# VectorE instead of ScalarE for the first four copies of transposed embeddings, and the embedding weights' split behind them

## The chip, the cores and the metric

One Trainium2 chip, all 8 of its cores, one program on each. The metric is the device time in microseconds (us) of the slowest core; lower is better. Cores 0 to 3 lie on one die, cores 4 to 7 on the other.

## What is computed

A one-layer tower on 16 sequences of 128 tokens, width 256. Cut to what matters here:

```python
h = tok_ref(x, head_emb, head_w, tail_emb0, tail_lin0, ...)   # adaptive input embedding: rows gathered from 4 tables, each times its own weight
h = h + attn_ref(layernorm(h), Wq, bq, Wk, bk, Wv, bv)        # Nystrom attention, 16 heads, 128 landmarks, 6 steps of an iterative inverse
h = h + ffn_ref(layernorm(h), w1, conv_w, conv_b, w2)         # quantized linear, depthwise convolution, silu, quantized linear
```

The attention's iterative inverse divides by a maximum taken over all 16 sequences and 16 heads of the softmax `kernel_2`. So every core computes embedding, layer norm, Q, K and the scores of all 16 sequences, and the rest only for its own two.

## The kernel before, in words

Each core writes its own instruction stream for each engine, and every dependence is a semaphore written out by hand. Each engine works strictly in the order of its list, so the order of the lists is what sets the order of the work.

The sequences go in 8 pairs (`PAIR` = 2, pair p, part 0 or 1, so sequence n = 2p + part). For a sequence n:

- GpSimd (POOL) issues two indirect gathers, `gather_heads(n)` (L478, 256 values per token into `space`) and `gather_tails(n)` (L484, 64 values into `tails`), in the order heads 0, tails 0, heads 1, and so on, in the loop at L501. Between them, at places named by `POWER_AFTER` (L91), it computes `power(p)`, the inverse square root of pair p's layer norm (L498): `power(0)` stands between heads 4 and tails 4, `power(1)` between heads 6 and tails 6. `power(p)` waits for `var_ready`.
- VectorE (DVE) spreads the tail rows into four masked slots: `place(n)` (L423), for n below 6; GpSimd does it for the later ones.
- TensorE (PE) transposes the 512 embedding columns: step `T` (L556, four 128x128 products into one PSUM bank).
- A copy takes the bank to SBUF. For the first two pairs (`PLAIN` = 2) it is one plain f32 copy of 128x512 into `embT_plain` (a part of `G`), by ScalarE (ACT), `embT_round` (L867). From pair 2 on ScalarE writes a rounded upper part and VectorE the rest (L1108), and products use three terms of split values.
- TensorE multiplies by the embedding weights: step `H` (L572 for pairs 0 and 1, eight f32 passes of 128x256; L575 from pair 2 on).
- VectorE takes the layer norm: `ln_stats` (L1068), `ln_variance` (L1077, L1080), GpSimd `power`, then `ln_norm` (L1089) writes `xhat`.
- TensorE transposes `xhat` (step `X`, L585), a copy takes it out (ScalarE, L879 for pairs 0 and 1), and TensorE computes `K` and `Q` (L595 for pairs 0 and 1). VectorE copies them with the bias (L1122, L1116).
- Then the scores (L628), the row maxima on VectorE (L1139), the exponentials on ScalarE (L893) and the column sums (L639), a unit of 8 heads at a time, 32 units.

TensorE's order at the start is written out in `FIRST_STEPS` (L83): T00, H00, T10, H10, T01, H01, T11, X0, H11, K0, T02, Q0, X1, T12, S0, H02, ... (here T10 is part 1 of pair 0, T01 part 0 of pair 1). Ahead of each of the first three `H` steps stand two f32 products that only keep TensorE running (L538).

The embedding weights `w_whole` come by DMA from SyncE (SP). ScalarE rounds them into `w_parts[0]` (L902, `round_weights(0)`), and VectorE writes what is left over into `w_parts[1]` (L435, `split_weights(0)`, 128x1024) and zeroes a corner of it (L1059). Only step H02 and later ones read these (L567). SyncE loads the K weights behind the landing of tails 3 (L444), the Q weights and their bias behind tails 4 (L447), the V weights behind tails 5 (L450).

VectorE's list around the change, before: place 0, split 0, memset, place 1, place 2, stats(0,0), stats(0,1), variance 0, place 3, norm 0, place 4, stats(1,0), stats(1,1), variance 1, place 5, the K copy of pair 0, norm 1, the Q copy of pair 0. ScalarE's list, before: round 0, T00, T10, T01, T11, X0, round 1, T02, X1, T12, round 2, exponentials.

Of the kernel before, what the change touches and what calls it, by code (L numbers as in the profile page):

```python
# [17 lines left out]
F32 = mybir.dt.float32  # L18
# [26 lines left out]
LOW_ROWS = slice(TAIL_W, 2 * TAIL_W)  # L45
# [5 lines left out]
PAIR = 2  # L51
# [61 lines left out]
def lm_tower(nc, tok, head_emb, tail_emb, wcat, wq, wk, wv, bq, bk, bv,  # L113
             w1, w2, conv_w, conv_b, out):
    with ExitStack() as ctx:
        def sb(name, shape, dt=F32):
            return ctx.enter_context(nc.sbuf_tensor(name, shape, dt))

        def sem(name):
            return ctx.enter_context(nc.semaphore(name))  # L120
# [8 lines left out]
        w_parts = [sb(f"w_part{x}", [128, WCH, D], F32R) for x in range(2)]  # L129
# [113 lines left out]
        w_split = sem("w_split")  # L243
        w_split_last = sem("w_split_last")
        w_low_zeroed = sem("w_low_zeroed")
# [10 lines left out]
        embT_ready = sem("embT_ready")  # L256
        embT_rounded = sem("embT_rounded")
        embT_copied = sem("embT_copied")
# [83 lines left out]
        def bank_of(step):  # L342
            return bank_at(USES.index(step))[1]
# [5 lines left out]
        def h_of(p, i):  # L349

            return sc[:, 2 + i, 0:D] if p == 0 else pair1[:, 0, i * D:(i + 1) * D]
# [7 lines left out]
        def w_pieces(w):  # L359

            return w[:, 0:4, :], w[:, WQ_AT:WK_AT, :], w[:, WK_AT:WCH, :]

        def emb_chunks(x, step):

            _, part, p = step
            upper, lower = (t[:, :, part * L:(part + 1) * L] for t in embT[p % 2])
            ps = bank_of(step).rearrange("p (c t) -> p c t", c=4)
            if x == 0:
                return [(embT_plain[p][:, :, part * L:(part + 1) * L] if p < PLAIN else upper, ps)]
            return [(lower[:, 0:3, :], upper[:, 0:3, :], ps[:, 0:3, :]), (upper[LOW_ROWS, 3, :], upper[LOW_ROWS, 3, :], ps[LOW_ROWS, 3, :])]  # L370
# [49 lines left out]
        def place(queue, engine, n):  # L420

            queue.wait_ge(tails_loaded[n], 16)
            engine.tensor_tensor(emb[:, n, HEAD_W:ROW].rearrange("p (t f e) -> p t f e", t=SLOTS, f=FOLD),  # L423
                                 tails[:, n, :].rearrange("p (f e) -> p f e", f=FOLD).unsqueeze(1).to_broadcast([128, SLOTS, FOLD, LAST_W]),
                                 masks[:, n, :, :].unsqueeze(3).to_broadcast([128, SLOTS, FOLD, LAST_W]), ALU.mult).then_inc(tails_placed[n], 1)
# [6 lines left out]
        def split_weights(queue, engine, x):  # L432

            queue.wait_ge(w_rounded, x + 1)
            engine.tensor_tensor(w_pieces(w_parts[1])[x], w_pieces(w_whole)[x], w_pieces(w_parts[0])[x].bitcast(F32),  # L435
                                 ALU.subtract).then_inc(w_split if x < 2 else w_split_last, 1)
# [419 lines left out]
        def _(sc_eng):  # L856
            act_e = sc_eng

            def embT_round(step):

                _, part, p = step
                act_e.wait_ge(embT_ready, 2 * p + part + 1)
                if p >= PLAIN + 2:

                    act_e.wait_ge(h_ready, PAIR * (p - 2) + part + 1)
                for dst, src in emb_chunks(0, step):
                    ins = act_e.activation(dst, src, ACT.Copy)  # L867
                ins.then_inc(embT_copied if p < PLAIN else embT_rounded, 1)
# [28 lines left out]
            def round_weights(x):  # L897

                act_e.wait_ge(*((wa_loaded, 16) if x == 0 else (wq_loaded, 32) if x == 1 else (wv_loaded, 32)))
                if x == 2:  # L900
                    act_e.wait_ge(wk_loaded, 32)
                act_e.activation(w_pieces(w_parts[0])[x], w_pieces(w_whole)[x], ACT.Copy).then_inc(w_rounded, 1)  # L902

            round_weights(0)
            embT_round(("T", 0, 0))
            embT_round(("T", 1, 0))
            embT_round(("T", 0, 1))
            embT_round(("T", 1, 1))
            x_round(("X", 0, 0))
            round_weights(1)  # L910
            embT_round(("T", 0, 2))
# [99 lines left out]
        def _(dve):  # L1011
# [26 lines left out]
            for k in range(FOLD):  # L1038
                ins = dve.scalar_tensor_tensor(out=masks[:, :, 2:4, k], in0=rest_f[:, :].unsqueeze(2).to_broadcast([128, NB, 2]), scalar=float(k),
                                               in1=in2_f[:, :].unsqueeze(2).to_broadcast([128, NB, 2]), op0=ALU.is_equal, op1=ALU.mult)  # L1040
# [7 lines left out]
            for a in range(2):  # L1048
                ins = dve.tensor_reduce(parity[:, a:a + 1], ident[:, :].rearrange("p (g a d) -> p a g d", a=2, d=HD)[:, a], AX.XY, ALU.add)
# [4 lines left out]
            dve.wait_ge(parity_ready, 1)  # L1054
            dve.wait_ge(masks_ready, 1)
            place(dve, dve, 0)
            split_weights(dve, dve, 0)
            dve.wait_ge(w_split, 1)
            dve.memset(w_parts[1][LOW_ROWS, 3, :].bitcast(F32), 0.0).then_inc(w_low_zeroed, 1)  # L1059
            place(dve, dve, 1)  # L1060

            def ln_stats(p, i):

                dve.wait_ge(h_ready, PAIR * p + (i + 1 if p == 0 else PAIR))
                if p > 0 and i == 0:

                    dve.wait_ge(var_ready, p)
                dve.bn_stats(stats[:, i, :], h_of(p, i)).then_inc(ln_steps, 1)  # L1068
# [13 lines left out]
            def ln_norm(p):  # L1082

                dve.wait_ge(rstd_ready, p + 1)
                if p > 0:

                    dve.wait_ge(xT_ready, p)
                for i in range(PAIR):
                    ins = dve.tensor_scalar(xhat[:, i, :], h_of(p, i), mv[:, i, 0:1], rstd[:, 1, i:i + 1], ALU.subtract, ALU.mult)  # L1089
                ins.then_inc(xhat_ready, 1)  # L1090

            def h_copy():

                for o in range(OWN):
                    dve.tensor_copy(h_own[:, o, :], h_of(OWN_PAIR, o)).then_inc(h_copied, 1)
# [68 lines left out]
            def st_copy(k):  # L1164
                o, q = OWN_GROUPS[k]
                dve.wait_ge(st_ready, k + 1)
                dve.tensor_copy(stv[:, o, GH * q:GH * (q + 1), 0:L], one2[:, :].rearrange("p (i l) -> p i l", i=GH)).then_inc(st_copied, 1)

            place(dve, dve, 2)
            ln_stats(0, 0)  # L1170
            ln_stats(0, 1)
            ln_variance(0)
            place(dve, dve, 3)
            ln_norm(0)
            place(dve, dve, 4)
            ln_stats(1, 0)
            ln_stats(1, 1)
# [27 lines left out]
            for at in range(FIRST_SLOT, NUNITS):  # L1205
                recip(at - 1)
                p = pair_at(at, STATS_AT)
# [4 lines left out]
                p = pair_at(at, Q_COPY_AT)  # L1212
                if p is not None and p < NPAIRS - 1:
                    run_front(("Q", 0, p))
                p = pair_at(at, NORM_AT)
# [4 lines left out]
                p = pair_at(at, LOWER_AT[1])  # L1220
# [7 lines left out]
                p = pair_at(at, K_COPY_AT)  # L1228
# [9 lines left out]
                p = pair_at(at, LOWER_AT[0])  # L1238
                if p is not None:
                    run_front(("T", 0, p))  # L1240
                p = pair_at(at, X_LOWER_AT)
# [198 lines left out]
            for b in range(OWN):  # L1440
                f = b - 1
                ff = f >= 0
                for it in range(IT):
# [41 lines left out]
                    if not ff and it == IT - 1:  # L1485
                        for o in range(OWN):
                            add_y(o)
                        for c in range(HC // 2):
                            for k in range(3):
                                ins = dve.tensor_scalar(taps[:, c, k, :], ident[:, :], cw_sb[:, c, k:k + 1], None, ALU.mult)  # L1490
# [13 lines left out]
            for c in range(HC // 2, HC):  # L1504
                dve.wait_ge(conv_begun, c - HC // 2 + 1)
                ins = dve.scalar_tensor_tensor(out=act[:, c, :], in0=hid[:, c, 0:L], scalar=cw_sb[:, c, 0:1], in1=act[:, c, :],
                                               op0=ALU.mult, op1=ALU.add)
# [55 lines left out]
```

## Time and profile before

| | us |
|---|---|
| median of 3 runs | 269.85 (269.58 to 279.43) |
| the profiled execution: its own time | 269.65 |
| the profiled execution: span of the slowest core (core 1) | 267.8 |
| busy in that span: TensorE products | 249.2 (93%) |
| busy: TensorE weight loads | 211.8 (79%) |
| busy: VectorE | 196.4 (73%) |
| busy: ScalarE | 171.1 (64%) |
| busy: GpSimd | 60.4 (23%) |

The profile is of one execution, in which each core has a trace of its own. Times in it count from the first instruction of that core. A span is from a core's first to its last instruction; the execution's own time has 1.85 us more than the longest span. In rows, an engine's idle time just before an instruction stands in brackets with what ended it. "issue" means that nothing in the profile explains the wait, "remote" that the last thing waited for came from something that the profile doesn't tie to an instruction. Matmul ends are modelled, so the start of the instruction that waits for a product is the better sign of when it was done.

### The profile page before, as it was taken

Reading aid. Unit: us, or ns where it says so; the run is one execution under the profiler, and the core shown is the slowest. Engines: PE = TensorE matmul, PEld = TensorE weight load, DVE = VectorE, ACT = ScalarE, POOL = GpSimd, SP = SyncE. Lnnn points to the kernel's source line nnn. Section 1 sums busy time; section 2 is a strip of 40 time slices with the busy share of each in tenths; the row PEclk is TensorE's granted clock in tenths of the full one; section 3 lists DMA queues with packets and bytes.
Section 4 is the critical chain, followed back from the end, with each engine's and each line's share of the span. In section 5 each row is a group of like instructions: output and inputs, shape, how many; then the busy total and the mean of one; then the engine's idle time right before and its main releaser. Section 6 shows DMA issues by size and latency. Waiting matters only on the chain.

```text
span 267.8 us, 6456 instructions; the slowest of 8 cores (261.4 to 267.8 us)
## 1 busy us (share of the span) xinstructions
PE 249.2 (93%) x2467; PEld 211.8 (79%) x2467; DVE 196.4 (73%) x442; ACT 171.1 (64%) x659; POOL 60.4 (23%) x79
## 2 busy tenths in 40 slices
PE   8769898999899999998899999999999999999894
PEld 8657786777687787776677699999859999995792
DVE  6613899776879777897688587999847698673775
ACT  3002486787997959979998866666635667663050
POOL 6736778787101010115400000000000000000000
PEclk9989999999999999999999999999999999999999
DMA  3010400000000000000000530000000000000000
GB/s 80 4 41 8 101 4 6 3 5 3 4 0 4 2 0 4 0 2 1 2 2 0 197 122 2 0 2 0 2 0 2 2 1 2 0 2 20 2 1 20
DMA packets 5118, 4.38 MB, mean 16 GB/s; under 512 B 1980, under 2 KB 4832, under 8 KB 5088
## 3 DMA queue, kind: packets, MB, share of 16 engines
q1 hardware_dynamic: 3808, 3.83, 4.9%
q0 software_dynamic: 1280, 0.15, 0.5%
q8 instruction: 19, 0.31, 0.4%
q14 instruction: 11, 0.09, 0.1%
HBM read 6.19 MB, written 0.26 MB: 24 GB/s over the span
## 4 chain that ended last, share of the span: by engine, by line
PE 72%; DVE 9%; ACT 9%; issue 4%; another core or an unknown queue 4%; DMA 1%; SPq 0%; DVEq 0%
PE sc L731 13%; PE sc L725 13%; PE sc L628 9%; PE pair L575 6%; PE one L639 5%; ACT e_buf L893 4%; PE pair L598 4%; PE pair L666 3%; PE sc L743 3%; DMA E<-in_wcat 1%; PE sc L750 1%; PE pair L572 1%; DVE nmax L1139 1%; PE pair L595 1%
## 5 line engine op out<-in xcount | busy, mean ns | idle before, releaser
L893 ACT ACTIVATE e_buf<-sc,nmax 128x128 f32<-128x128 f32 x224 | 79.1, 408 | 3.9 <-DVE nmax L1139 3.5
L893 ACT ACTIVATION_READ_ACCUMULATOR e_buf<-sc,nmax 128x1 f32 x224 | 55.3, 248 | 0.0
L1139 DVE TENSOR_REDUCE nmax<-sc 128x8 f32<-128x1024 f32 x32 | 39.0, 1220 | 6.3 <-PE sc L628 5.8
L628 PE MATMUL sc<-qk_space 32*128 32x256 f32 x256 | 36.4, 400 | 3.7 <-ACT e_buf L893 2.1
L731 PE MATMUL sc<-space,e_buf 128*128 128x128 f32 x320 | 38.0, 276 | 0.2 <-DVE space L1294 0.2
L725 PE MATMUL sc<-E 128*128 128x128 f32 x320 | 37.5, 276 | 0.1
L731 PEld LDWEIGHTS sc<-space,e_buf 128*128 128x128 f32 x320 | 36.7, 192 | 0.4 <-DVE space L1294 0.4
L725 PEld LDWEIGHTS sc<-E 128*128 128x128 f32 x320 | 36.5, 192 | 0.5 <-DVE E L1263 0.3
L1294 DVE SCALAR_TENSOR_TENSOR space<-E,e_buf 128x512 f32<-128x512 f32 x40 | 27.3, 690 | 11.2 <-ACT e_buf L949 11.1
L953 ACT ACTIVATE E<-sc 128x512 f32<-128x512 f32 x40 | 23.9, 597 | 13.8 <-PE sc L731 13.7
L949 ACT ACTIVATE e_buf<-sc 128x512 f32<-128x512 f32 x40 | 23.9, 597 | 12.5 <-PE sc L725 12.5
L628 PEld LDWEIGHTS sc<-qk_space 32*128 32x128 f32 x256 | 22.6, 184 | 10.0 <-issue 6.3
L532 POOL TENSOR_TENSOR rstd<-rstd,half 128x1 f32<-128x1 f32 x2 | 1.2, 590 | 118.0 <-DVE rstd L1344 118.0
L575 PE MATMUL pair<-w_part,embT 128*128 128x256 f32 x132 | 18.7, 290 | 0.0
L478 POOL DMA_INDIRECT space<-in_head_emb,idx_head x16 | 17.1, 1070 | 6.9 <-POOL tails L430 3.2
L639 PE MATMUL one<-e_buf,rz 128*32 128x128 f32 x448 | 18.0, 279 | 0.4 <-DVE rz L1154 0.4
L484 POOL DMA_INDIRECT tails<-in_tail_emb,idx_tail x16 | 17.0, 1062 | 4.2 <-issue 4.2
L639 PEld LDWEIGHTS one<-e_buf,rz 128*32 128x32 f32 x448 | 10.5, 109 | 9.3 <-issue 7.8
L575 PEld LDWEIGHTS pair<-w_part,embT 128*128 128x128 f32 x132 | 16.5, 189 | 0.6 <-issue 0.5
L498 POOL TENSOR_TENSOR rstd<-rstd,half 128x2 f32<-128x2 f32 x8 | 5.8, 727 | 49.2 <-DVE rstd L1080 48.2
L538 PE MATMUL sc<-ones 128*128 128x128 f32 x80 | 12.5, 329 | 1.2 <-POOL ones L469 1.2
L598 PE MATMUL pair<-xT,w_part 128*128 128x256 f32 x96 | 13.4, 288 | 0.0
(205 smaller groups left out, 401.5 us busy)
## 6 DMA issues: line engine op xcount, KB each, us to landing
qk_space<-in_w SPq DMA_DIRECT2D x2, 1024.0 KB, 8.3
E<-in_wcat SPq DMA_DIRECT2D x1, 512.0 KB
space<-in_head_emb,idx_head POOLq DMA_INDIRECT x16
tails<-in_tail_emb,idx_tail POOLq DMA_INDIRECT x16, 2.3
E<-in_wk SPq DMA_DIRECT2D x1, 256.0 KB, 2.6
E<-in_wq SPq DMA_DIRECT2D x1, 256.0 KB
E<-in_wv SPq DMA_DIRECT2D x1, 256.0 KB
out<-y_out SPq DMA_DIRECT2D x2, 128.0 KB, 2.3
```

The lines of the kernel that those rows point to most:

```text
L478: nc.gpsimd.indirect_dma_start(out=emb[:, n, 0:HEAD_W], out_offset=None, in_=head_emb, in_offset=bass.IndirectOffsetOnAxis(ap=idx_head[:, ...
L575: mm = pe.matmul(h_of(p, part), embT[p % 2][x][:, c, cols], w_parts[y][:, c, :], start=(c == 0 and x + y == 0), stop=(c == 3 and y == 1))
L598: mm = pe.matmul(ps[:, t * PT:(t + 1) * PT], w_parts[x][:, at + c, t * 128:(t + 1) * 128], xT[y][:, c, :], start=(c == 0 and x + y == 0), ...
L628: mm = pe.matmul(sc[:, j, t * 2 * L:(t + 1) * 2 * L], qT[p % 3][r, t, i * L:(i + 1) * L], kT[p % 3][r, t, :, i * L:(i + 1) * L], start=Tru ...
L639: mm = pe.matmul(one1[CW * k:CW * (k + 1), o:o + L], row_window(at, h), e[:, h, :], start=(at == 0 and h < 4), stop=(at == NUNITS - 1), sk ...
L725: mm = pe.matmul(sc[:, g, i * L:(i + 1) * L], E[:, b, g, i, :], E[:, b, g, i, :], start=True, stop=True)
L731: mm = pe.matmul(sc[:, g, i * L:(i + 1) * L], Q[:, g, i, :], W[:, g, i, :], start=True, stop=True)
L893: ins = act_e.activation(e[:, h, :], sc[:, j, o:o + L], ACT.Exp, bias=nmax[:, at % 2, h:h + 1], accum_out=rsum[:, at % 2, h:h + 1])
L949: act_e.activation(Q[:, g, :, :], sc[:, g, :].rearrange("p (i l) -> p i l", i=GH), ACT.Copy).then_inc(q_copied, 1)
L953: act_e.activation(E[:, b, g, :, :], sc[:, g, :].rearrange("p (i l) -> p i l", i=GH), ACT.Copy, scale=0.25).then_inc(e_copied, 1)
L1139: dve.tensor_reduce(nmax[:, at % 2, :], sc[:, 2 * u:2 * u + 2, :].rearrange("p j (i l) -> p (j i) l", i=4), AX.X, ALU.max, negate=True).th ...
L1294: dve.scalar_tensor_tensor(out=W[:, g, :, :], in0=E[:, b, g, :, :], scalar=3.0, in1=Q[:, g, :, :], op0=ALU.mult, op1=ALU.add).then_inc(w_r ...
```

## The change

ScalarE no longer copies T00, T10, T01 and T11. VectorE does, with a new function `plain_copy` that waits for the same semaphore and signals the same one. The split of the embedding weights and its memset move from behind place 0 to behind the copy of T11. VectorE's list becomes: place 0, T00, place 1, T10, place 2, stats(0,0), T01, stats(0,1), variance 0, place 3, norm 0, T11, split 0, memset, place 4, stats(1,0), and on as before.

```diff
@@ -902,10 +902,6 @@
                 act_e.activation(w_pieces(w_parts[0])[x], w_pieces(w_whole)[x], ACT.Copy).then_inc(w_rounded, 1)
 
             round_weights(0)
-            embT_round(("T", 0, 0))
-            embT_round(("T", 1, 0))
-            embT_round(("T", 0, 1))
-            embT_round(("T", 1, 1))
             x_round(("X", 0, 0))
             round_weights(1)
             embT_round(("T", 0, 2))
@@ -1054,10 +1050,6 @@
             dve.wait_ge(parity_ready, 1)
             dve.wait_ge(masks_ready, 1)
             place(dve, dve, 0)
-            split_weights(dve, dve, 0)
-            dve.wait_ge(w_split, 1)
-            dve.memset(w_parts[1][LOW_ROWS, 3, :].bitcast(F32), 0.0).then_inc(w_low_zeroed, 1)
-            place(dve, dve, 1)
 
             def ln_stats(p, i):
 
@@ -1088,6 +1080,14 @@
                 for i in range(PAIR):
                     ins = dve.tensor_scalar(xhat[:, i, :], h_of(p, i), mv[:, i, 0:1], rstd[:, 1, i:i + 1], ALU.subtract, ALU.mult)
                 ins.then_inc(xhat_ready, 1)
+
+            def plain_copy(step):
+
+                _, part, p = step
+                dve.wait_ge(embT_ready, PAIR * p + part + 1)
+                for dst, src in emb_chunks(0, step):
+                    ins = dve.tensor_copy(dst, src)
+                ins.then_inc(embT_copied, 1)
 
             def h_copy():
 
@@ -1166,12 +1166,20 @@
                 dve.wait_ge(st_ready, k + 1)
                 dve.tensor_copy(stv[:, o, GH * q:GH * (q + 1), 0:L], one2[:, :].rearrange("p (i l) -> p i l", i=GH)).then_inc(st_copied, 1)
 
+            plain_copy(("T", 0, 0))
+            place(dve, dve, 1)
+            plain_copy(("T", 1, 0))
             place(dve, dve, 2)
             ln_stats(0, 0)
+            plain_copy(("T", 0, 1))
             ln_stats(0, 1)
             ln_variance(0)
             place(dve, dve, 3)
             ln_norm(0)
+            plain_copy(("T", 1, 1))
+            split_weights(dve, dve, 0)
+            dve.wait_ge(w_split, 1)
+            dve.memset(w_parts[1][LOW_ROWS, 3, :].bitcast(F32), 0.0).then_inc(w_low_zeroed, 1)
             place(dve, dve, 4)
             ln_stats(1, 0)
             ln_stats(1, 1)
```

## Rows read from the trace of the kernel before

**Rows 1.** The cores: span and mean granted TensorE clock of four of them

```profile
core 1: 267.8 us, clock 0.991
core 2: 264.1 us, clock 0.998
core 3: 265.9 us, clock 0.999
...
core 7: 261.4 us, clock 1.000
```

**Rows 2.** Timeline of TensorE, core 1: start, us, what [idle before]

```profile
8.85 0.74 PE L556 MATMUL pair<-ident,space 128*128 128x128 f32 x4
...
13.63 0.60 PE L556 MATMUL one<-ident,space 128*128 128x128 f32 x4
...
17.04 3.36 PE L572 MATMUL sc<-E,G 128*128 128x256 f32 x8 [2.36 <-ACT G L867]
20.18 0.96 PE L556 MATMUL sc<-ident,space 128*128 128x128 f32 x4
...
24.95 1.99 PE L572 MATMUL pair<-E,G 128*128 128x256 f32 x8 [0.25 <-issue]
...
28.95 1.89 PE L595 MATMUL sc<-G,E 128*128 128x256 f32 x8
31.30 0.63 PE L585 MATMUL sc<-ident,xhat 128*128 128x128 f32 x4 [0.46 <-issue]
```

**Rows 3.** Timeline of TensorE, core 7: the second X step

```profile
25.76 0.63 PE L585 MATMUL sc<-ident,xhat 128*128 128x128 f32 x4
```

**Rows 4.** Timeline of ScalarE, core 1: the copies of T00, T10 and T01

```profile
11.15 0.60 ACT L867 ACTIVATE G<-pair 128x512 f32<-128x512 f32 x1 [4.79 <-remote]
16.39 0.60 ACT L867 ACTIVATE G<-one 128x512 f32<-128x512 f32 x1 [4.64 <-remote]
21.19 0.60 ACT L867 ACTIVATE G<-sc 128x512 f32<-128x512 f32 x1 [4.20 <-PE sc L556]
```

**Rows 5.** Timeline of GpSimd, core 1: heads 2, power 0, tails 5

```profile
9.70 1.41 POOL L478 DMA_INDIRECT space<-in_head_emb,idx_head  x1 [0.27 <-issue]
...
21.43 0.83 POOL L498 TENSOR_TENSOR rstd<-rstd,half 128x2 f32<-128x2 f32 x1 [5.12 <-DVE rstd L1080]
...
25.06 1.00 POOL L484 DMA_INDIRECT tails<-in_tail_emb,idx_tail  x1 [0.27 <-issue]
```

**Rows 6.** Timeline of VectorE, core 1: split 0, stats(0,1), norm 0, place 5, norm 1

```profile
9.01 1.22 DVE L435 TENSOR_TENSOR w_part<-E,w_part 128x1024 fp32r<-128x1024 f32 x1
...
20.43 0.43 DVE L1068 BATCH_NORM_STATS2 stats<-sc 128x6 f32<-128x256 f32 x1 [5.12 <-PE sc L572]
...
22.30 0.99 DVE L1089 TENSOR_SCALAR xhat<-sc,mv,rstd 128x256 f32<-128x256 f32 x2 [0.63 <-POOL rstd L498]
...
28.50 0.42 DVE L423 TENSOR_TENSOR space<-tails,masks 128x256 f32<-128x256 f32 x1 [0.27 <-DMA tails<-in_tail_emb,idx_tail]
...
30.16 0.99 DVE L1089 TENSOR_SCALAR xhat<-pair,mv,rstd 128x256 f32<-128x256 f32 x2
```

**Rows 7.** Timeline of SyncE's queue, core 1: the load of the Q weights

```profile
25.11 0.37 SPq L448 DMA_DIRECT2D E<-in_wq  x1
```

**Rows 8.** Chain that ended last, core 2: start, us, what

```profile
16.94 0.54 POOL rstd L498
...
17.96 4.34 DMA tails<-in_tail_emb,idx_tail
...
22.73 2.68 DMA bq_sb<-in_bq
```

**Rows 9.** VectorE's 128x512 copies from PSUM, core 1: ns min/median/max

```profile
L1167 DVE COPY stv<-one x7: 639/681/682, 130.3 to 150.2; 128x512 f32<-128x512 f32 x7
```

**Rows 10.** DMA issues of the page: times issued, median us from issue to landing

```profile
tails<-in_tail_emb,idx_tail POOLq DMA_INDIRECT x16, 2.3
```

**Rows 11.** Stretch of core 1: us, busy of each engine, granted clock (after POOL), DMA

```profile
12.00:20.00 8.00, 5.64 (x24) 4.63 (x24) 0.86 (x2) 0.60 (x1) 3.50 (x4) 0.84 0.14 35
```

## Prediction

> **What bounds the kernel now.** I read the list of cores first. The time is that of core 1, 267.8 us; core 2 has 264.1, core 3 265.9, core 7 261.4 [rows 1]. Then I read TensorE's timeline for where the cores part. The transposes of the second `xhat` (step X1) start at 31.30 on core 1 and at 25.76 on core 7 [rows 2, 3]: 5.5 us apart, and at the end the two are 6.4 apart. From X1 to the end core 1 takes 236.5 and core 7 235.6. So what the first 31 us lose is carried to the end almost one for one, and I need only find where X1 goes. Nothing the change touches runs behind X1.
>
> Three things set X1's start. First, a ladder of transposes, copy, products: on core 1 the copies of T00, T10 and T01 start at 11.15, 16.39 and 21.19 [rows 4]. Each copy is on the path for its length, because the H step behind it starts within 0.1 us of its end (16.39 + 0.60, H10 at 17.04 [rows 2, 4]). Second, the layer norm of pair 0 and GpSimd's list: `power(0)` runs at 21.43, right behind stats(0,1) at 20.43 and the variance, and GpSimd had stood idle 5.12 us for it [rows 5, 6]. Behind it are queued tails 4, heads 5 and tails 5 (25.06). Third, SyncE's list: the Q weights are asked for at 25.11 [rows 7], when tails 4 has landed, and the V weights behind tails 5. The chain of waits on core 2 shows that this second and third thing can be the one that ends last: it runs from power 0 at 16.94 over tails 4 (4.34 us to landing) and the Q bias (2.68 us) into the Q products [rows 8]. On core 1 the last link is VectorE's: place 5 waits for tails 5 and runs at 28.50, then come the K copy and norm 1 at 30.16, and X1 starts 1.14 us later [rows 2, 6].
>
> **The change, part by part.** *ScalarE's four copies go.* ScalarE waited 4.79, 4.64 and 4.20 us ahead of the first three [rows 4] and is late for nothing, so taking them off gives nothing.
>
> *VectorE's four copies come, 128x512 f32 from PSUM.* The same shape from PSUM takes VectorE 0.64 to 0.68 us [rows 9] against ScalarE's 0.60 [rows 4]. I take 0.68, so +0.08 a copy. T00 and T10 make T01's transposes 0.16 us later on core 1.
>
> *Place 1 and place 2 go behind T00 and T10.* Each takes 0.42 as place 5 does [rows 6] and ends before the transposes that need it (T10 at 13.63, T01 at 20.18 [rows 2]): nothing. If tails 1 or 2 landed late, the stall would be TensorE's either way.
>
> *T01's copy goes ahead of stats(0,1).* This is the costly edit. Before, stats(0,1) ran at 20.43, as soon as H10's products were done [rows 6]. Now VectorE, strictly in order, first waits for T01's transposes, which were ready at 21.19 [rows 4] and are ready at 21.35 with the 0.16 above. It copies until 22.03, and only then takes the statistics: 22.03 - 20.43 = +1.6 us. Queued behind the waiting copy are the variance, place 3 and norm 0, and for them wait GpSimd (power 0) and all gathers behind it. Power 0 goes from 21.43 to 23.0, norm 0 from 22.30 to 23.9, tails 5 from 25.06 to 26.65 [rows 5, 6]. GpSimd has no slack there: it already stood idle for this release [rows 5].
>
> *T11's copy goes behind norm 0.* Norm 0 takes 0.99 [rows 6] and now ends at 24.9; the copy needs 0.68, so H11 starts at 25.6 instead of 24.95 [rows 2]: +0.65. By this path alone X1 would be 0.65 late.
>
> *The split (1.22) and memset (about 0.3) move from 9.01 to about 25.6.* They end at 27.1, ahead of place 4 and stats(1,0), which now has its products at 25.6 + 1.99 = 27.6 [rows 2, 6]. H02 needs the split only behind S0, well after X1. So the cover is H11's products; without it stats(1,0) would be up to 0.5 late. At the old place it lay over a gather, heads 2, that took 1.41 instead of the 1.00 of tails 5 [rows 5]. At the new place it ends at 26.8, and tails 5 starts at 26.65 inside it: bounds 0 and +0.41; for 0.15 of overlap I take +0.1, since heads 2 lost about as much as it overlapped (9.70 to 10.23 [rows 5, 6]).
>
> The Trainium skill, page "SBUF — State Buffer", section "Who interferes with whom", has a VectorE instruction with two SBUF inputs contend with a GpSimd instruction that reads SBUF, but infers that descriptor generation is not held by it. By that inference this term would be 0 and the sum 0.1 lower; the stretched gather of 1.41 [rows 5] speaks against it, so the measurement decides.
>
> *What is last at X1.* Tails 5 is issued at 26.75 instead of 25.06, +1.7. It had landed at 28.50 [rows 6], 3.44 after its issue; with the same delay it lands at 30.2. Pair 0's K products are then long done (+0.65), so place 5, the K copy and norm 1 follow as before, 1.66 and 1.14 apart [rows 2, 6]: X1 at 33.0. The Q path gives less: its load is asked for at 25.11 + 1.6 = 26.7, and if it lands about 2.7 later (as on core 2 [rows 8]) with the bias issued 0.4 behind, the Q products start at 29.9 instead of 28.95 [rows 2] and end at 31.8, before 33.0. The landing delay is the unknown: at the low end, if tails 5 lands in the 2.3 us that the page gives as the median for these gathers [rows 10], place 5 is free at 29.1 and the Q products bind at 31.8 to 32: +0.7. At the high end, with the 4.34 of tails 4 on core 2 [rows 8], X1 is at 33.9: +2.6. I take +1.7, since core 1's own row is the nearest one.
>
> The sum: 1.6 (0.16 + 0.76 wait + 0.68 copy) + 0.1 = +1.7 at X1 on core 1, carried to the end. Core 3 has a similar ladder and stays 1.9 lower. The profiled execution took 269.65, span 267.8 and 1.85 around it, 0.2 under the median 269.85. Forecast 269.65 + 1.7 = 271.35, said as 271.3 us.
>
> **The rivals.** *Hidden.* Tails 5 lands early or place 5's delay is taken up, and only the H11 and Q paths are left: +0.65 to +0.9, about 270.4. For it: 2.3 us is the usual landing, and only core 1's own row has 3.44. Against: the Q weights' load, which starts as tails 5 is issued, moves along with it.
>
> *Faster.* On core 1 the transposes of T00 are over by their rows at 9.59, but their release comes at 11.15; T10's at 14.23, but the release at 16.39 [rows 2, 4]. That is 1.56 and 2.16 us for which the program has no reason. If this lateness hangs on what VectorE does then (the split, from 9.01 to 10.23 [rows 6], lies over the first) and goes with it, core 1 gains 3.7 and loses 1.7. It decides from the point where more than 1.7 us goes. Were it gone on all cores they would stand as core 7, 261.4 plus the same 1.7 for the reordering and 1.85: 265.0. Were it gone on core 1 alone, core 3 would set the end at 265.9 + 1.7 + 1.85 = 269.4. Against it: nothing on VectorE covers the second lateness, and core 7, with the same split at the same place in its list, has X1 5.5 us earlier [rows 2, 3].
>
> *Half clock.* The granted clock of core 1 was 0.84 from 12 to 20 us [rows 11], that is the 1.2 GHz level for some 2.5 us, after idle stretches of which the last was 2.36; H10 took 3.36 instead of 1.99 and T01's transposes 0.96 instead of 0.60 [rows 2], 1.7 in all. The change puts 0.65 more idle ahead of H11 and up to 1 ahead of X1. If a second such stretch falls there: 271.3 + 1.7 = 273.0. Against: these idles are shorter than 2.36.
>
> *The change doesn't reach the end.* The copies and the order move what the diff says and still don't reach the end because other waits absorb them: 269.8. Against it speaks the carry of 236.5 and 235.6.
>
> **How the numbers follow.** The forecast's mechanism (X1 later by 1.2 to 2.6) 0.56; hidden 0.18; faster 0.10; half clock 0.08; no effect at the end 0.08. The predicted time is 271.3. For 8 in 10 the range leaves out the faster case and the far end of the half clock: 269.2 to 272.9. A measurement tells a change of about 2% (5.4 us) from none. None of the cases reaches that but the ends of two: faster by over 2% needs all the lateness gone and more (0.02), slower by over 2% needs two or three half clock stretches on one core (0.02); within 2% 0.96.
>
> **What would show it.** VectorE's copies at 0.64 to 0.69 us; stats(0,1) 0.7 us or more behind the start of T01's copy on every core, and power 0 right behind it; power 0, tails 4, tails 5 and the Q load each about 1 to 1.7 us later relative to H10's end; the split at about 25.6 with H02 not waiting for it; place 5 still waiting for tails 5 on core 1; X1 later, and X1 to end still 235.6 to 236.7. If power 0 is no later, or X1 is later by less than 0.5 with power 0 late, the step that fails is that GpSimd's list has no slack. If the releases of T00 and T10 on core 1 come promptly, the faster rival holds.

## The result, and the profile after

| | before | after |
|---|---|---|
| median | 269.72 (269.41 to 279.43, 4 runs) | 273.93 (273.36 to 274.58, 4 runs) |
| the profiled execution: own time, span of the slowest core | 269.65, 267.8 (core 1) | 273.36, 271.5 (core 7) |
| busy: TensorE products, VectorE, ScalarE | 249.2, 196.4, 171.1 | 250.5, 199.5, 168.8 |

After to before is 1.0147 [1.0102, 1.0192]: slower by some 4.0 us; the interval excludes no change and, just, 2%. Forecast were 271.3 and a range to 272.9, so the direction is right and the size is not: +4.0 instead of +1.7. Times here and below are medians of all runs of a kernel; ratios leave out, on both sides, the executions in which a die ran some per cent longer at a lower clock, so a median and its ratio need not agree.

The cores after (span and mean granted TensorE clock), to be read beside [rows 1]:

```profile
core 0: 263.9 us, clock 1.000
core 1: 268.6 us, clock 0.981
core 2: 265.4 us, clock 0.994
core 3: 265.2 us, clock 0.994
...
core 7: 271.5 us, clock 0.980
```

A release is here the signal by which TensorE tells a waiting engine that a product is done. Cores 0 to 3 are the place to read the change, since theirs come promptly; such cores are called quiet or undisturbed below, and a die of them the quiet die. In the profile before, the quiet cores are 4 to 7, and core 7 stands for them, of which [rows 3] showed one line. Its timeline (start, us, engine, line; idle before):

```profile
15.34 0.43 DVE L1068 BATCH_NORM_STATS2 stats<-sc 128x6 f32<-128x256 f32 x1 [0.82 <-PE sc L572]
15.77 0.60 ACT L867 ACTIVATE G<-sc 128x512 f32<-128x512 f32 x1 [2.52 <-PE sc L556]
...
16.36 0.73 POOL L498 TENSOR_TENSOR rstd<-rstd,half 128x2 f32<-128x2 f32 x1
...
17.28 1.07 POOL L484 DMA_INDIRECT tails<-in_tail_emb,idx_tail  x1 [0.19 <-issue]
...
19.89 1.00 POOL L484 DMA_INDIRECT tails<-in_tail_emb,idx_tail  x1 [0.27 <-issue]
...
20.80 0.37 SPq L448 DMA_DIRECT2D E<-in_wq  x1
...
22.73 0.42 DVE L423 TENSOR_TENSOR space<-tails,masks 128x256 f32<-128x256 f32 x1
```

The same stretch after, core 1 (here `plain_copy` is L1089, the statistics L1060, norm L1081, ScalarE's copy of X L879):

```profile
15.96 0.69 DVE L1089 COPY G<-sc 128x512 f32<-128x512 f32 x1 [1.82 <-PE sc L556]
16.57 0.42 DVE L1060 BATCH_NORM_STATS2 stats<-sc 128x6 f32<-128x256 f32 x1
...
17.57 0.83 POOL L498 TENSOR_TENSOR rstd<-rstd,half 128x2 f32<-128x2 f32 x1 [1.62 <-DVE rstd L1072]
...
18.58 1.07 POOL L484 DMA_INDIRECT tails<-in_tail_emb,idx_tail  x1 [0.19 <-issue]
...
19.92 1.00 POOL L478 DMA_INDIRECT space<-in_head_emb,idx_head  x1 [0.27 <-issue]
19.94 1.24 DVE L435 TENSOR_TENSOR w_part<-E,w_part 128x1024 fp32r<-128x1024 f32 x1
...
20.97 0.37 SPq L448 DMA_DIRECT2D E<-in_wq  x1
21.19 1.00 POOL L484 DMA_INDIRECT tails<-in_tail_emb,idx_tail  x1 [0.27 <-issue]
...
25.53 0.42 DVE L423 TENSOR_TENSOR space<-tails,masks 128x256 f32<-128x256 f32 x1 [2.09 <-DMA tails<-in_tail_emb,idx_tail]
...
28.32 0.63 PE L585 MATMUL sc<-ident,xhat 128*128 128x128 f32 x4 [2.32 <-DVE xhat L1081]
28.98 0.60 ACT L879 ACTIVATE G<-sc 128x512 f32<-128x512 f32 x1 [3.88 <-PE sc L585]
```

Read the two against each other. T01's copy now stands in front of stats(0,1): 15.34 became 16.57, power 0 16.36 became 17.57, tails 4 17.28 became 18.58, tails 5 19.89 became 21.19, all +1.2 to +1.3. So far the forecast's mechanism. Then comes what it didn't have. Before, tails 5 was issued 0.91 ahead of the Q load (20.80) and had landed when VectorE reached place 5 (22.73). After, the Q load is asked for first (20.97), tails 5 follows 0.22 later, and VectorE stands 2.09 us for it: 25.53 - 21.19 = 4.34 us from issue to use. X1 goes from 25.76 to 28.32, +2.6 for 1.3 us of later issue, and TensorE is idle for 2.32 us ahead of it. Core 7 is the earliest of its die: over the four quiet cores X1 is at 25.8 to 26.4 before and at 28.3 to 28.6 after. And a late landing isn't new: on core 5 of before tails 5 was issued at 19.96, the Q load 0.54 behind it, and VectorE stood 0.74 us for tails 5, until 23.63, which is 3.67 after its issue. So it's not the order of the two requests alone that counts.

What follows X1 differs too. The stretch from 28 to 42 us (columns: length, busy of PE, PEld, DVE, ACT, POOL, then the granted clock), core 1, and below it core 0:

```profile
28.00:42.00 14.00, 13.34 (x58) 10.60 (x59) 8.71 (x15) 7.85 (x35) 6.99 (x10) 0.63 0.06 9
```

```profile
28.00:42.00 14.00, 13.05 (x100) 10.60 (x102) 13.02 (x26) 9.14 (x37) 9.74 (x14) 1.00 0.19 19
```

A clock of 0.63 over 14 us is some 10.2 us at the 1.2 GHz level. In this time TensorE is as busy (13.34 against 13.05) but ends 58 instructions, not 100. From X1 to the end core 1 takes 240.2 us (268.55 - 28.32), core 0 235.3. Cores 2 and 3 have 3.4 us at this level there and take 236.9. Before, no core had any between 28 and 42 us.

Core 7, the slowest, lies on the other die, where releases come late as they did on core 1 of before [rows 4]: T00's transposes were over at 9.58 and are copied at 11.88, 2.3 later (1.56 on that core 1); T10's release is 0.6 late (2.16 there). Its timeline:

```profile
11.88 0.69 DVE L1089 COPY G<-pair 128x512 f32<-128x512 f32 x1 [2.79 <-remote]
...
12.62 3.78 PE L572 MATMUL sc<-E,G 128*128 128x256 f32 x8 [2.60 <-DVE G L1089]
...
26.25 0.37 SPq L448 DMA_DIRECT2D E<-in_wq  x1
26.29 1.00 POOL L484 DMA_INDIRECT tails<-in_tail_emb,idx_tail  x1 [0.27 <-issue]
...
29.65 0.43 DVE L423 TENSOR_TENSOR space<-tails,masks 128x256 f32<-128x256 f32 x1 [1.12 <-DMA tails<-in_tail_emb,idx_tail]
...
32.44 0.63 PE L585 MATMUL sc<-ident,xhat 128*128 128x128 f32 x4 [1.37 <-issue]
...
34.22 0.60 ACT L879 ACTIVATE G<-sc 128x512 f32<-128x512 f32 x1 [3.96 <-PE sc L585]
34.96 1.62 PE L628 MATMUL sc<-qk_space 32*128 32x256 f32 x8 [1.45 <-ACT G L879]
```

X1 is at 32.44, against 31.30 on the slowest core before: +1.1. The rest takes 239.1 against 236.5: +2.6. So on the core that sets the time in this profile most of the loss lies behind X1. In the other profile of this kernel it doesn't (after_again, below). The starts of the row maxima (the first four and the ninth of 32, counted from X1; worked out from the traces) show where:

```
                         1st   2nd   3rd   4th   9th   end
before, core 1           2.7   5.7  12.3  15.2  35.9  236.5
before, core 7           2.7   5.7  12.3  15.2  35.0  235.6
after, core 0            2.7   5.7  12.3  15.2  35.0  235.3
after, core 2 (3.4 half) 2.7   6.6  13.8  16.7  36.5  236.9
after, core 1 (10.2)     3.4   8.1  17.1  20.0  39.8  240.2
after, core 7 (3.4)      4.2   7.8  14.9  17.9  38.6  239.1
```

Core 7 starts its first maximum 1.5 later: the copy of X1 runs at 34.22, 1.8 after X1's start, where core 1 has 0.66. The release of the transposes came late. The stretch at half clock adds 1.2 by the fourth.

### The profile page after: what moved, and what is told of

The parts are those of the page before. It is cut to its first block, busy times and chain, and to the rows that moved or that the text cites. A ratio compares the mean times of both kernels' runs of the same rounds, so it can differ in the third digit from the quotient of the medians.

```text
span 271.5 us, 6456 instructions; the slowest of 8 cores (263.9 to 271.5 us)
## 1 busy us (share of the span) xinstructions
PE 250.5 (92%) x2467; PEld 212.5 (78%) x2467; DVE 199.5 (73%) x446; ACT 168.8 (62%) x655; POOL 60.2 (22%) x79
## 4 chain that ended last, share of the span: by engine, by line
PE 68%; ACT 10%; issue 9%; DVE 9%; POOL 3%; another core or an unknown queue 1%; DMA 1%; POOLq 0%; DVEq 0%
PE sc L731 13%; PE sc L725 12%; PE sc L628 9%; ACT e_buf L893 6%; PE pair L575 5%; PE one L639 4%; PE pair L666 3%; PE pair L598 3%; PE sc L743 3%; PE sc L750 1%; PE one L556 1%; PE pair L595 1%; POOL space L478 1%; ACT rows L953 1%; PE sc L784 1%
## 5 line engine op out<-in xcount | busy, mean ns | idle before, releaser
L893 ACT ACTIVATION_READ_ACCUMULATOR e_buf<-sc,nmax 128x1 f32 x224 | 56.4, 253 | 0.0
L1302 DVE SCALAR_TENSOR_TENSOR space<-E,e_buf 128x512 f32<-128x512 f32 x40 | 27.3, 689 | 11.2 <-ACT e_buf L945 11.1
L628 PEld LDWEIGHTS sc<-qk_space 32*128 32x128 f32 x256 | 22.7, 185 | 11.4 <-issue 7.9
L575 PE MATMUL pair<-w_part,embT 128*128 128x256 f32 x132 | 19.8, 301 | 0.0
L575 PEld LDWEIGHTS pair<-w_part,embT 128*128 128x128 f32 x132 | 17.6, 200 | 0.9 <-DVE embT L1108 0.7
L484 POOL DMA_INDIRECT tails<-in_tail_emb,idx_tail x16 | 16.1, 1008 | 4.2 <-issue 4.2
L598 PEld LDWEIGHTS pair<-xT,w_part 128*128 128x128 f32 x96 | 11.7, 188 | 1.6 <-issue 1.4
```

The lines of the kernel that those rows point to most:

```text
L575: mm = pe.matmul(h_of(p, part), embT[p % 2][x][:, c, cols], w_parts[y][:, c, :], start=(c == 0 and x + y == 0), stop=(c == 3 and y == 1))
L598: mm = pe.matmul(ps[:, t * PT:(t + 1) * PT], w_parts[x][:, at + c, t * 128:(t + 1) * 128], xT[y][:, c, :], start=(c == 0 and x + y == 0), ...
L628: mm = pe.matmul(sc[:, j, t * 2 * L:(t + 1) * 2 * L], qT[p % 3][r, t, i * L:(i + 1) * L], kT[p % 3][r, t, :, i * L:(i + 1) * L], start=Tru ...
L893: ins = act_e.activation(e[:, h, :], sc[:, j, o:o + L], ACT.Exp, bias=nmax[:, at % 2, h:h + 1], accum_out=rsum[:, at % 2, h:h + 1])
L1302: dve.scalar_tensor_tensor(out=W[:, g, :, :], in0=E[:, b, g, :, :], scalar=3.0, in1=Q[:, g, :, :], op0=ALU.mult, op1=ALU.add).then_inc(w_r ...
```

## Experiments

Three theories. *Order*: the loss comes from holding stats(0,1), power 0 and GpSimd's list behind T01's copy. *Copies*: it comes from VectorE's slower copies and its fuller list. *Split*: it comes from the split at its new place. The first has parts to tell apart: the meeting of tails 5 with the Q load, and the half clock behind X1.

**after_again.** The changed kernel again.

> The changed kernel once more, beside the variants, on their chip. Both theories: 273 to 274.5 us, +1.3 to +1.7% over the kernel before; X1 at 28.3 to 28.7 us on cores without late releases, and a stretch at the 1.2 GHz level behind X1 on several cores.

273.24 us, 1.0147 [1.0098, 1.0195]. The loss repeats. In this profile the late releases were on cores 0 to 3, and cores 0, 2 and 4 had 10.2 us at half clock behind X1 (X1 to end 240.5 to 240.6). Yet the longest span is that of core 3 (270.5), which has no half clock there:

```profile
17.66 0.69 DVE L1089 COPY G<-one 128x512 f32<-128x512 f32 x1 [6.25 <-remote]
18.41 3.37 PE L572 MATMUL sc<-E,G 128*128 128x256 f32 x8 [4.48 <-DVE G L1089]
...
23.17 0.42 DVE L1060 BATCH_NORM_STATS2 stats<-sc 128x6 f32<-128x256 f32 x1
...
34.55 0.63 PE L585 MATMUL sc<-ident,xhat 128*128 128x128 f32 x4 [1.02 <-issue]
```

This is core 1's case of before once more, H10 at half clock for 3.37 us. From the start of H10 to stats(0,1) it takes 4.76 instead of 3.39 us, +1.37, and from there to X1 11.4 instead of 10.9. X1 to the end is 236.0. T10's release came 4.2 us late here (2.16 on core 1 of before). So on this core the whole loss lies ahead of X1, and it is carried to the end one for one. Another run of this kernel looks the same by its clock: its slowest core, 3, took 271.1 us at a mean clock of 0.994, which is room for some 3 us at half clock in all.

**stats_wait.** The kernel before, with only the order of the change.

```diff
             ln_stats(0, 0)
+            dve.wait_ge(embT_copied, 3)
             ln_stats(0, 1)
```

> The kernel before (ScalarE copies, split at its old place), with one wait added: VectorE waits for the copy of T01 before stats(0,1). Order theory (the copy of T01 ahead of stats(0,1) holds power 0 and the gathers behind it): nearly the whole loss appears without any VectorE copy: power 0 at 17.3 to 17.5 instead of 16.4, place 5 at 25 or later, X1 at 28.0 to 28.4 on undisturbed cores instead of 25.8 to 26.4, time 272.5 to 274. Engine theory (the slower VectorE copies and the moved split make the loss): X1 within 0.5 of before, time 269.5 to 270.3.

272.68 us, 1.0067 [1.0021, 1.0113]. Power 0 at 17.40 on undisturbed cores, X1 at 27.4 to 28.5, and half-clock stretches behind X1 on three cores. With ScalarE still copying and the split at its old place, the wait alone gives a loss clear of no change, at the middle of the interval under half of the whole; the forecast was nearly all of it.

**t01_scalar.** The change, but ScalarE copies T01.

```diff
             round_weights(0)
+            embT_round(("T", 0, 1))
...
             ln_stats(0, 0)
-            plain_copy(("T", 0, 1))
             ln_stats(0, 1)
```

> The changed kernel with the copy of T01 alone back on ScalarE; T00, T10, T11 on VectorE and the split behind T11. Order theory: power 0 back at 16.5 to 16.7, X1 at 26.0 to 26.9 on undisturbed cores, time 269.5 to 271. Engine theory: the three other copies and the split still cost, X1 at 28 or later, time 272.5 or more.

271.05 us, 1.0049 [1.0012, 1.0086]. Power 0 at 16.54, X1 at 26.7 to 27.8, no core at half clock behind X1. So, by the middles of the intervals, one of four copies carries two thirds of the loss. The forecast had X1 at 26.9 at most.

**t01_t11_scalar.** The same with T11 too by ScalarE.

> The changed kernel with T01 and T11 back on ScalarE: VectorE copies T00 and T10 alone, and the split stands behind norm 0. Order theory: the copies that stand where VectorE would wait anyway cost 0.09 each: X1 at 26.0 to 26.9 on undisturbed cores, time +0 to +1 us (269.5 to 270.6). Engine theory: still 1.5 us or more over before.

270.58 us, 1.0036 [1.0007, 1.0065]: not told apart from t01_scalar, nor from the moved split alone (split_only, 1.0039).

**stats_first.** The change with all four copies on VectorE, but T01's behind the variance.

```diff
-            plain_copy(("T", 0, 1))
             ln_stats(0, 1)
             ln_variance(0)
+            plain_copy(("T", 0, 1))
             place(dve, dve, 3)
```

> The changed kernel with stats(0,1) and the variance of pair 0 ahead of the copy of T01 instead of behind it. Order theory: power 0 back at 16.4 to 16.6 on undisturbed cores, H01 about 0.45 later than in the changed kernel, X1 at 26.4 to 27.4 there, no stretch at 1.2 GHz behind X1, time 270 to 271.3. Engine theory (VectorE copies and the moved split themselves): X1 at 28 or later, time 273 or more.

270.68 us, 0.9998 [0.9914, 1.0082]. Its timeline, core 2:

```profile
15.53 0.43 DVE L1060 BATCH_NORM_STATS2 stats<-sc 128x6 f32<-128x256 f32 x1 [1.17 <-PE sc L572]
16.28 0.17 DVE L1072 TENSOR_SCALAR rstd<-mv 128x2 f32<-128x2 f32 x1
16.36 0.68 DVE L1089 COPY G<-sc 128x512 f32<-128x512 f32 x1
16.54 0.73 POOL L498 TENSOR_TENSOR rstd<-rstd,half 128x2 f32<-128x2 f32 x1 [0.33 <-DVE rstd L1072]
...
17.10 1.99 PE L572 MATMUL pair<-E,G 128*128 128x256 f32 x8 [0.72 <-DVE G L1089]
...
20.13 1.00 POOL L484 DMA_INDIRECT tails<-in_tail_emb,idx_tail  x1 [0.30 <-issue]
...
21.50 0.37 SPq L448 DMA_DIRECT2D E<-in_wq  x1
...
26.53 0.63 PE L585 MATMUL sc<-ident,xhat 128*128 128x128 f32 x4
```

The ladder is longer than after's (H01 at 17.10 instead of 16.71), the copies are the same, and no loss is measured: the interval, three runs on this side, ends below that of the change (1.0082 against 1.0102), but leaves room for the split's 1.0039. Power 0 is back (16.54), tails 5 goes ahead of the Q load again (20.13 and 21.50), X1 is at 26.53 without idle of TensorE. *Copies* falls as the main cause.

**split_only.** The kernel before with the split and its memset behind norm 0.

```diff
             place(dve, dve, 0)
-            split_weights(dve, dve, 0)
...
             ln_norm(0)
+            split_weights(dve, dve, 0)
```

> The kernel before with the split and memset behind norm 0 and nothing else changed. Order theory: the moved split costs nothing on odd cores, and where it meets the gather heads 5 (even cores) tails 5 is issued up to 1.1 later; X1 at 25.8 to 26.8, time within 1 us of before. If the split is a part of the loss: 270.6 or more.

270.6 us, 1.0039 [1.0011, 1.0067]. Tails 5 at 20.55 to 20.74 instead of 19.9 to 20.2 on undisturbed cores, X1 at 26.5 to 27.3, no half clock behind X1. A loss of 1 us that the forecast had at 0.1: the *Split* theory holds for about a quarter of the whole.

**split_early.** The change with the split between stats(0,0) and T01's copy.

> The changed kernel with the split and its memset between stats(0,0) and the copy of T01 instead of behind T11. In the changed kernel the split at 19.9 lies over the gather heads 5 of the even cores, which then issue tails 5 at 22.3 instead of 21.2. If that is the split: tails 5 at 21.2 on all undisturbed cores. X1 there 28.0 to 28.6 on even and odd cores alike, so the time stays at 272.5 to 274. If the split's new place were a large part of the loss: time 271 or less.

273.41 us, 1.0087 [0.9991, 1.0182]. Inconclusive: the interval holds both no change and the full loss. Its profile tells what the split does to GpSimd (below): tails 5 at 21.2 to 21.3 on all undisturbed cores instead of 22.3 on the even ones.

**q_early.** The change without SyncE's wait for tails 4 ahead of the Q load.

```diff
-            sp.wait_ge(tails_loaded[4], 16)
             sp.dma_start(w_whole[:, WQ_AT:WK_AT, :], ...)
```

> The changed kernel with SyncE asking for the Q weights right behind the K weights (behind tails 3) instead of behind tails 4, so that the Q load can't meet tails 5. If tails 5 lands late because it meets the Q load: tails 5 lands 2.3 to 2.8 us after its issue instead of 4.3, place 5 before 24.5, X1 at 26.6 to 27.2 on undisturbed cores, time 271 to 272 (power 0 is still 1 us late), and the half clock stretch behind X1 goes on most cores. If the late landing has another cause: X1 stays at 28.3 or later and time at 273 to 274.5.

272.91 us, 1.015 [1.0093, 1.0206]. Core 7, the GpSimd row, then VectorE's (here tails is L483):

```profile
21.28 0.99 POOL L483 DMA_INDIRECT tails<-in_tail_emb,idx_tail  x1 [0.27 <-issue]
...
23.65 0.43 DVE L423 TENSOR_TENSOR space<-tails,masks 128x256 f32<-128x256 f32 x1
```

With the Q load at 16.8 instead of 21.0, tails 5 is there 2.4 us after its issue, not 4.34, and X1 on this core is at 26.45. On the quiet cores 4 and 5 it is there within 2.52 and 2.38. So the meeting with the Q load is what makes the 4.3 us of core 1. It is not the only way to a late landing: on core 6, whose Q load is as early, VectorE stood 2.45 us for tails 5, 3.48 from issue to use. And the time isn't better: core 2, on the die with late releases, and core 6, on the other, had half clock behind X1 (3.4 and 10.2 us; X1 to end 238.0 and 240.4).

**before_q_early** and **before_q_early2.** The same edit on the kernel before, the second in five rounds.

> The kernel before with the Q load right behind the K load. Order theory: Q products no longer wait for their weights (start 23.3 to 23.7 on undisturbed cores instead of 23.7 to 24.4), X1 stays at 25.5 to 26.2 since norm 1 sets it; time 269 to 269.9, no stretch behind X1. If the early load slows the gathers of pair 1 and 2 instead, X1 is later and time 270 or more.

> The kernel before with the Q load behind the K load, once more, as the version most likely to beat both: 268.6 to 269.4 us, ratio to before 0.995 to 1.000; X1 at 25.7 to 26.7 on undisturbed cores, no stretch at 1.2 GHz behind X1. If the first run of it was chance: ratio 0.999 to 1.004.

269.1 us, 0.994 [0.986, 1.002], and 270.06 us, 1.0013 [0.9983, 1.0044]: no gain, and the second time is above its forecast.

**fill_x1.** The change, with 8 f32 products that nobody reads ahead of X1, to keep TensorE running there.

> The changed kernel with 8 unused f32 products of 128x128 (16 passes, about 1.8 us) ahead of X1, where TensorE idles 1 to 2.3 us. Half clock theory (the idle ahead of X1 is what lets the clock fall behind it, and this makes 2 to 3 of the 4 us): no core has a 1.2 GHz stretch that begins between 29 and 35 us, every core takes 235.3 to 236.8 from X1 to the end, X1 itself 0 to 0.8 later on cores that idled less, time 271 to 272. If the clock falls for another reason: stretches of 3.4 or 10.2 us behind X1 on 2 or more cores as in the changed kernel, time 273 to 274.5.

274.47 us, 1.0152 [1.0076, 1.0227]. On the quiet die the theory held: no core at half clock between 29 and 35 us, X1 to end 235.4 to 235.6, spans 263.3 to 263.9. The time isn't shorter all the same. On the other die cores 5 and 7 both had 6.8 us at half clock (X1 to end 240.5 and 239.7). Core 5, where X1 was 0.3 later than on core 7 of after, its transposes' copy again late, fell to it 1.7 us later than that core did:

```profile
28.00:36.00 8.00, 6.70 (x49) 5.95 (x47) 5.26 (x14) 2.83 (x5) 6.40 (x9) 1.00 0.32 63
36.00:44.00 8.00, 8.00 (x33) 6.04 (x30) 5.17 (x7) 5.89 (x32) 4.87 (x6) 0.57 0.02 3
```

So my theory that the idle ahead of X1 on quiet cores sets the time falls. For the late die it isn't tested, as half clock stayed there.

**pool_later.** The kernel before, and nothing changed on VectorE, ScalarE or TensorE: GpSimd zeroes its buffer `Y` once more (it is zero already) between the wait for `var_ready` and power 0.

```diff
                     pool.wait_ge(half_ready, 1)
+                    nc.gpsimd.memset(Y[...], 0.0).then_inc(y_zeroed, 1)
```

> The kernel before with one memset of about 0.94 us on GpSimd between the release of the variance and power 0 (it zeroes again a buffer that is still zero). No copy is moved and VectorE's order is as before, so stats(0,1) stays at 15.3 to 15.4 on undisturbed cores. Order theory in its last form (what costs is GpSimd's list, not VectorE's): power 0 at 17.3, tails 5 at 21 and up, place 5 at 24 to 25.7, X1 at 27.4 to 28.5 there, two or more cores with a stretch at 1.2 GHz behind X1, time +2 to +4 us over before (271.6 to 273.6). If VectorE's own delay (statistics, norms) were what costs: X1 at 26.7 or less and time within 1 us of before.

273.84 us, 1.0145 [1.0075, 1.0216]: at the middle of the interval the whole loss, from 0.95 us on one engine that is busy for a quarter of the span. The interval is wide (three runs), and stats_wait, which holds power 0 as long (17.40 there, 17.2 to 17.4 here), gave 1.0067 [1.0021, 1.0113]. Together they show that GpSimd's delay costs time, not that it costs all 4 us. Core 6:

```profile
16.31 0.95 POOL L497 MEMSET Y<- 128x1024 f32 x1
...
17.23 0.73 POOL L500 TENSOR_TENSOR rstd<-rstd,half 128x2 f32<-128x2 f32 x1
18.00 0.99 DVE L1091 TENSOR_SCALAR xhat<-sc,mv,rstd 128x256 f32<-128x256 f32 x2 [1.28 <-POOL rstd L500]
18.15 1.07 POOL L484 DMA_INDIRECT tails<-in_tail_emb,idx_tail  x1 [0.19 <-issue]
...
20.72 0.37 SPq L448 DMA_DIRECT2D E<-in_wq  x1
...
20.83 1.20 POOL L484 DMA_INDIRECT tails<-in_tail_emb,idx_tail  x1 [0.30 <-issue]
...
24.53 0.42 DVE L423 TENSOR_TENSOR space<-tails,masks 128x256 f32<-128x256 f32 x1 [1.71 <-DMA tails<-in_tail_emb,idx_tail]
...
27.32 0.63 PE L587 MATMUL sc<-ident,xhat 128*128 128x128 f32 x4 [1.72 <-DVE xhat L1091]
```

It is after's picture, on a core of the late die that itself has prompt releases up to X1: tails 5 issued 0.11 behind the Q load, 3.7 us to its use, VectorE waiting for it, 1.7 us of idle ahead of X1. But here the quiet cores have X1 at 27.0 to 27.7, lose only some 1.2 us (262.8 to 263.4 against 261.4 to 262.1 before) and have no half clock behind X1, where the forecast was two or more stretches; only core 7, on the late die, has one, of 3.4 us. The slowest core, 5, has X1 at 32.13 and 239.7 us behind it, with no stretch at half clock behind X1: its fourth row maximum starts 17.1 after X1 instead of 15.2 and its ninth 39.1 instead of 35.9, behind releases that come 1.8 to 2.8 us late.

## Why the prediction missed

**Direction and first link held.** The costly edit is T01's copy ahead of stats(0,1). stats_first takes back this order alone and 0.9998 is measured, below the change's interval; stats_wait and pool_later hold GpSimd's power 0 by about 1 us and cost 1.0067 and 1.0145. So the list has no slack: power 0 and tails 5 came +1.2 to +1.3 later. What failed are terms behind it: the landing of tails 5 on the quiet cores, and half clock, which was left out of the sum.

**The copies: right.** 0.69 and 0.68 us, ladder steps of 3.21 instead of 3.12 us, so +0.09 each against +0.08. Taking ScalarE's off gave nothing, as said. H11 came 0.54 later on quiet cores (20.08 against 19.54), forecast 0.65.

**The wait ahead of stats(0,1): a bit smaller.** Forecast from core 1 it was 1.6; on quiet cores it is 1.2 (15.34 to 16.57), 0.2 of it from the ladder. Core 1's own case, with H10 at half clock and T01's transposes slow behind it, came again on core 3 of after_again, where the wait is +1.37; the forecast without its 0.16 from the ladder is 1.44.

**The landing of tails 5: mis-sized.** The term was 3.44, with bounds 2.3 and 4.34; cores 0 to 3 measured 3.4 to 4.3 from issue to use, where core 7 of before had at most 2.84. The forecast moved the Q load by the same 1.6 as tails 5. It moved by 0.17 (20.80 to 20.97), since tails 4 landed 3.5 us after its issue before and 2.4 after. So the two requests came to lie 0.22 us apart instead of 0.91. "Moves along with it" is the phrase that failed on quiet cores. On core 7 of after it held: the Q load went from 25.11 to 26.25, tails 5 from 25.06 to 26.29, and took 3.36 from issue to place 5 against 3.44 on core 1 of before. X1 rose by 1.1 there, less than the 1.7 forecast.

**"Carried to the end almost one for one": failed on the slowest core of the profile, and is the larger error there.** X1 to end went from 236.5 to 239.1. On the slowest core of after_again it held (236.0), and X1 itself was 3.25 later than on core 1 of before. Half clock was given 0.08 and left out of the sum, "against: these idles are shorter than 2.36". Idles of 1.97 to 2.32 us ahead of X1 were followed by stretches at 1.2 GHz on cores 1, 2 and 3, at a price of 1.3 to 1.6 us (3.4 us long) and 4.6 to 4.9 (10.2 us long), read from X1 to end against 235.3 to 235.6. Core 0, with 2.06, had none. Nor does the length of this idle tell it elsewhere: after 1.63 and 1.71 us there were 10.2 us at half clock in after_again (cores 2 and 0), after 2.14 none in split_early (core 3), after 1.05 3.4 us in t01_t11_scalar (core 1). The Trainium skill, page "TensorE: Matmul & The Clock Gate", section "Why this matters for your kernels", warns of idle gaps between bursts of products as what sends the clock back; the trace agrees, and here gaps of 2 us were followed by it on three cores of four.

How much of the 4.0 is clock? Twice the missing clock times the span gives a core's time at half level. For the slowest core of each run that the ratios use, its mean is 5.3 us before (49 runs) and 9.6 after (7 runs of after and after_again), 9.1 in pool_later (3), 5.9 in stats_first (3), 5.5 in split_only (9). By the prices above (4.6 for 10.2, so 0.45 a us) the extra 4.3 us cost some 2.0, an estimate, and the remaining 2 would be X1 and late releases. It is a rough one: stats_wait has 11.0 us of it (8 runs) and q_early 13.3 (4), and their losses are 1.0067 and 1.015, so half clock and loss don't go together run by run. The half-clock rival (273.0, chance 0.08) named this mechanism and came nearest of all cases; its 1.7 is the price of a short stretch, a long one costs nearly three times that.

**The split: "+0.1" holds for no core.** It is 0 or 1.1 us on heads 5, see below; on core 7 it was 0. split_only gives 1.0 us for the move alone, of which its rows explain 0.5 to 0.7 (tails 5 and X1 on quiet cores).

**The rivals.** *Hidden* and *doesn't reach the end* are excluded by the ratio. *Faster* is false: late releases stayed in every profile, on one die, with the split at either place.

**What stays open.** What makes the releases late, and why a GpSimd list that is 1 us later puts more of them, and more half clock, behind X1 on the slowest core. fill_x1 and q_early each removed one link on quiet cores and left the time as it was, so neither link on those cores carries it. On the late die q_early removed the meeting too (tails 5 is used 2.4 us after its issue on cores 1 and 3), but half clock stayed there in both. The share of each in the 4.0 us is estimated, not shown. That a part of it, clear of no change, follows from GpSimd's delay is shown; that all of it does is argued, as stats_wait, with the same delay, gave 1.0067 and at most 1.0113.

## What to carry to other kernels

Before an instruction is put ahead of another on an in-order engine, follow what the second one releases, even to an engine that is idle for three quarters of the span: about 1 us of delay there cost some 2 us at the end in one experiment and 4 in another. Where two transfers are asked for within a microsecond of each other, check how close the edit brings them, not only when each starts. And where rows show half clock behind an idle of TensorE, as [rows 2, 11] did, a new idle costs its length plus a chance of that: price the chance in the sum.

## What the runs showed of the hardware

**A split and a gather: who starts first.** After, on GpSimd of core 2, heads 5 starts 0.02 us behind the split's 19.94:

```profile
19.96 2.06 POOL L478 DMA_INDIRECT space<-in_head_emb,idx_head  x1 [0.30 <-issue]
22.33 1.00 POOL L484 DMA_INDIRECT tails<-in_tail_emb,idx_tail  x1 [0.30 <-issue]
```

On core 1 it starts 0.02 ahead of the split and takes 1.00 (shown above). The split ends at 21.15, and 2.06 is 1.19 of standing and 0.87 of work. Heads 2 of before fits: 10.23 (the split's end) + 0.88 = 9.70 + 1.41 [rows 5, 6]. So the gather isn't slowed by an overlap, it stands until the split is over. The Trainium skill, page "SBUF — State Buffer", section "Who interferes with whom", says that "Issue order, not op shape, decides who blocks", and the rows agree for the gather, which is held only when it comes second; the split isn't held when it does (1.24 us against 1.21). The page's inference that descriptor generation isn't held by such an instruction doesn't stand here, by 1.1 us.

**Late releases.** In the profiles, waits on TensorE's products end 0.2 to 4.2 us later than the rows have them done, on exactly one of the two dies, between 9 and 66 us, while gathers run. The 4.2 is T10 on core 3 of after_again, whose transposes were over at 13.48 and were copied at 17.66. Which die it is doesn't hang on the kernel (4 to 7 in after, 0 to 3 in after_again). It goes with the chip: of the kernel before, all 19 executions on one chip had their slowest core among 0 to 3, and on two others 28 of 29 and 6 of 7 had it among 4 to 7.
